# Preparing the next image's score tiles inside the routing stage, and delaying the last column folds

### What is the reference?

```python
# layer 0, per image, on the group-normalized image
Xd = X[:, :, ::2, ::2]                                   # 32x32 locations
norms = sqrt(sum(conv_W * conv_W))                       # conv_W: 3x3 patches of Xd
Wn = conv_W / maximum(norms, EPS)
scores = einsum('bpcuv,blcuv->blp', Xp, Wn)              # 1024 x 1024
yi = softmax(scores * mm * SCALE, axis=1) * mm
canvas = canvas.at[...].add(einsum('blij,blcuv->bcijuv', yi, deconv_W))
x = x + canvas[:, :, 1:1 + H, 1:1 + W] / 4.0
# layer 1
t = t + attention(_ln_t(t))                              # 4096 tokens, 4 heads
x2 = _ln_t(t)                                            # input of the gate
logits = einsum('bsd,ed->bse', x2, gate_w) + gate_b
probs = softmax(logits, axis=1)
vals, idx = top_k(probs.transpose(0, 2, 1), 8)           # 8 tokens for each of 64 experts
pooled = einsum('bked,bke->bed', gathered, topv)
# two small layers per expert, and the weighted result added back to the chosen tokens
```

### What does the change do?

The buffers that the head of the contextual attention fills (`wgt`, `e`, `stage`, `shuf`, `C`, `XT`) get fixed places outside the stages, and the routing stage is laid out around them. The head's work for the next image moves into the routing stage, and into `first_image` for image 0: the sums of squares and the weights, the parities (from ScalarE to GpSimd), the turned source, and the products of score tiles 0 and 1. The next image is loaded into the place of `rest` at the start of the routing stage, its statistics and its group normalization come ahead of the token normalization, and X is loaded a second time for the residual. The contextual attention now starts with the softmax of tiles 0 and 1. Tiles 2 and 3 are scored and turned one by one, from tile 4 on a tile is turned after the next one's scores, and the folds of the last tiles come two tiles later. The loop's last routing stage prepares image 0 again, in both kernels.

```diff
+        def gram_part(pe, pt, product, v):
+
+            wt, part = ((0, first.low_hi), (0, first.low_lo), (1, first.low_hi))[product]
+            pe.wait_ge(sem("parts_ready"), 2 if product == 1 else 1)
+            pe.wait_ge(sem("shifted_ready"), 3 * wt + v + 1)
+            if pt:
+                pe.wait_ge(sem("squares_read"), 1)
+            begin = computed_from(pt)
+            for u in range(3):
+                for n in range(begin // 4, 2):
+                    lo = max(begin, 4 * n)
+                    win = part[:, u:u + LOW, v:v + LOW].rearrange("p (q t) c -> p t q c", t=LT)[:, lo:4 * n + 4]
+                    last = nc.tensor.matmul(ps[:, 2 * pt + n, (lo - 4 * n) * P:BANK],
+                                            first.shifted[wt][v][:, pt + u, :, :].rearrange("p q c -> p (q c)"),
+                                            win, start=(product == 0 and v == 0 and u == 0), stop=(product == 2 and v == 2 and u == 2))
...
+        def read_squares(dve, chain):
+
+            dve.wait_ge(sem("squares_summed"), 1)
+            chain(nc.vector.tensor_copy(shuf[0][:, 0:2 * BANK], ps[:, 2:4, :].rearrange("p a n -> p (a n)")))
+            nc.vector.tensor_copy(shuf[0][:, 2 * BANK:PAD * PAD], ps[:, 7, 0:PAD * PAD - 2 * BANK]).then_inc(sem("squares_read"), 1)
...
+        def take_parities(pool):
+
+            pool.wait_ge(sem("parts_ready"), 1)
+            for a in range(2):
+                tiles = LT + a
+                for i in range(2):
+                    into = xs[:, a, i, 0:tiles * P].rearrange("p (t q c) -> p t q c", q=ROWS, c=LOW)
+                    for q in range(ROWS):
+                        r0 = 2 * LT * q + 1 - a
+                        ins = nc.gpsimd.tensor_copy(into[:, :, q, :], first.xg[:, r0:r0 + 2 * tiles - 1:2, i:IMG:2])
+                    ins.then_inc(sem("parity_ready"), 1)
...
                     @block.sync
                     def _(sp):
+                        following = bass.ds((b + 1) & (NIMG - 1), 1)
+                        load_image(sp, other, following)
                         sp.dma_start(t_d[bass.ds(b, 1)].rearrange("a p n -> (a p) n"), X[:]).then_inc(sem("store"), 16)
                         sp.wait_ge(sem("store"), 16)
                         sp.wait_ge(sem("ln_tr"), NC)
-                        load_image(sp, bass.ds((b + 1) & (NIMG - 1), 1))
+                        sp.dma_start(X[:], x[following].rearrange("a c h w -> (a c) (h w)")).then_inc(sem("x_back"), 16)
...
                     @block.tensor
...
                         ln_tensor(pe)
-                        ln_tensor_back(pe, tok)
-                        for g in range(NC):
-                            pe.wait_ge(sem("ln_out"), NC if g >= 4 else g + 1)
-                            nc.tensor.matmul(ps[0:E, g, :], wgT[:], xnT[:, g * BANK:(g + 1) * BANK],
-                                             start=True, stop=True).then_inc(sem("logits_ready"), 1)
-                        pe.wait_ge(sem("logits_out"), NC)
+                        pe.wait_ge(sem("ln_raw"), NC)
                         group_statistics(pe)
+                        for v in range(3):
+                            gram_part(pe, 0, 0, v)
+                        sum_squares(pe)
+                        for g in range(NC + 2):
+                            if g < NC:
+                                turn_back(g)
+                            if g >= 2:
+                                logits(g - 2)
+                        for product in range(1, 3):
+                            for v in range(3):
+                                gram_part(pe, 0, product, v)
+                        for product in range(2):
+                            for v in range(3):
+                                gram_part(pe, 1, product, v)
...
                         last.then_inc(sem("pooled_done"), 1)
+                        for v in range(3):
+                            gram_part(pe, 1, 2, v)
+                        for k in range(LT + 1):
+                            turn_source(pe, k)
 
                     @block.scalar
                     def _(act):
...
+                        group_root(act)
+                        shift_columns(act, 0)
+                        shift_columns(act, 1)
+                        for g in range(NC + 2):
+                            if g < NC:
+                                act.wait_ge(sem("ln_back"), g + 1)
+                                nc.scalar.activation(xnT[:, g * BANK:(g + 1) * BANK], ps[:, 4 + g % 2, :], ACT.Copy).then_inc(sem("ln_out"), 1)
...
+                        root_norms(act)
+                        for k in range(LT + 1):
+                            keep_source(act, k)
...
                     @block.vector
                     def _(dve):
                         chain = chain_of(dve, sem("chain_dve"))
-                        ln_vector(dve, chain, tok, st, mv, w, y, t)
+                        ln_statistics(dve, tok, st, range(NC // 2))
+                        channel_statistics(dve, chain, other)
+                        chain(ln_statistics(dve, tok, st, range(NC // 2, NC)))
+                        ln_variance(chain, st, mv, w)
+                        group_variance(dve, chain)
+                        normalize_channels(dve, chain, other)
+                        ln_normalize(dve, chain, tok, mv, w, y, t, lambda g: read_squares(dve, chain) if g == 3 else None)
...
-                        channel_statistics(dve, chain)
+                        sum_columns(dve, chain)
                         dve.wait_ge(sem("probs_ready"), 1)
...
-                        group_variance(dve, chain)
-                        normalize_channels(dve, chain)
+                        sum_rows(dve, chain)
+                        weigh_patches(dve, chain)
                         dve.wait_ge(sem("pooled_done"), 1)
...
# contextual_attention, VectorE
-                for pt in range(LT):
-                    dve.wait_ge(sem("scores_ready"), pt + 1)
...
+                for pt in range(2):
+                    weigh(pt)
+                    finish(pt)
+                for pt in range(2):
+                    fold_columns(pt)
+                for pt in range(2, 4):
+                    weigh(pt)
+                    finish(pt)
+                    fold_columns(pt)
+                for pt in range(4, 6):
+                    weigh(pt)
+                    finish(pt)
+                for pt in range(6, LT):
+                    weigh(pt)
+                    fold_columns(pt - 2)
+                    finish(pt)
+                for pt in range(LT - 2, LT):
+                    fold_columns(pt)
...
# contextual_attention, TensorE
-                for pt in range(LT):
+                turn_kept(1)
+                for pt in range(2):
                     transpose_exps(pt)
-                    if pt + 2 < LT:
-                        scores(pt + 2)
+                for pt in range(2, 4):
+                    scores(pt)
+                    transpose_exps(pt)
+                scores(4)
+                for pt in range(5, LT):
+                    scores(pt)
+                    transpose_exps(pt - 1)
+                transpose_exps(LT - 1)
```

More of the change, by code:

```diff
@@ L54 @@
 NEG = E // EG
+NX = 4 * LT + 2
+EARLY = 2
 WBUFS = 4
@@ L70, with source_tile, computed_from @@
     shifted: list
+    wgt: object
+@dataclass
+class ContextParts:
+    e: list
+    nmx: object
+    zs: object
+    rz: object
+    stage: list
+    shuf: list
+    C: list
+    XT: object
+    xs: object
+def source_tile(n):
+    if n < 4 * LT:
+        return n // (2 * LT), n // LT % 2, n % LT
+    return 1, n - 4 * LT, LT
+def computed_from(pt):
+    return pt - 1 if pt % 4 == 3 else pt
 def split_rows(ap):
@@ L287, in ln_scalar, with ln_statistics @@
                     then(g)
-        def ln_vector(dve, chain, tok, st, mv, w, y, t, then=None):
-            for g in range(NC):
+        def ln_statistics(dve, tok, st, groups):
+            for g in groups:
                 dve.wait_ge(sem("ln_raw"), g + 1)
@@ L294, in ln_vector, with ln_variance @@
                     last = nc.vector.bn_stats(st[:, 4 * g + r, :], tok[:, 4 * g + r, :])
-            chain(last)
+            return last
+        def ln_variance(chain, st, mv, w):
             for j in range(NT):
@@ L299, in ln_vector, with ln_normalize @@
             nc.vector.tensor_scalar(w[:], mv[:, :, 1], LN_EPS, None, ALU.add).then_inc(sem("ln_var"), 1)
+        def ln_normalize(dve, chain, tok, mv, w, y, t, then=None):
             dve.wait_ge(sem("ln_root"), 1)
@@ L411, in clear_margins, with channel_statistics @@
             nc.gpsimd.memset(first.sq[:], 0.0).then_inc(sem("margins"), 1)
-        def channel_statistics(dve, chain):
+        def channel_statistics(dve, chain, source):
             gst, gmv, ge2 = first.gst, first.gmv, first.ge2
@@ L418, in channel_statistics @@
                     dve.wait_ge(sem(f"x_in{k * LOADS // NC}"), 16)
```

(78 more changed lines are left out.)

277 lines of the change are left out of this document (137 added, 140 removed).

### Where does the old version spend its time?

How to read it: one execution, slowest core, us unless ns; L and a number is a source line. 1 busy time by engine, 2 the same in 40 slices (tenths; PEclk the granted TensorE clock), 3 DMA queues, 4 the chain that set the end, 5 groups by cost and what they waited for, 6 DMA issues and landing times. The chain is left out here.

```text
span 3412.2 us, 60506 instructions
## 1 busy us (share of the span) xinstructions
PE 3046.9 (89%) x25663; PEld 1390.6 (41%) x25663; DVE 2619.8 (77%) x2633; ACT 2426.5 (71%) x2974; POOL 232.5 (7%) x323
## 2 busy tenths in 40 slices
PE   4789999996978999998778999999687999999669
PEld 3644333333744333333654333333473433333345
DVE  4757899898557989988584899899675789989823
ACT  3319999995417999996533999998541999999510
POOL 1000000000000000000000000000000000000000
PEclk9899999997989999998789999999698999999779
DMA  0004565552001555554000555555100355555388
GB/s 29 1 0 87 117 129 119 125 125 81 1 0 45 125 114 128 126 117 115 14 0 1 117 126 123 121 126 108 63 1 0 81 114 126 126 117 126 85 312 338
DMA packets 66032, 325.12 MB, mean 95 GB/s; under 512 B 15488, under 2 KB 15904, under 8 KB 34512
## 3 DMA queue, kind: packets, MB, share of 16 engines
q0 software_dynamic: 36608, 251.67, 33.3%
q1 hardware_dynamic: 27984, 60.97, 5.2%
q10 hardware_dynamic: 1152, 8.39, 0.6%
HBM read 64.69 MB, written 21.43 MB: 25 GB/s over the span
## 5 line engine op out<-in xcount | busy, mean ns | idle before, releaser
L1271 DVE TENSOR_TENSOR S<-S,ring 128x2048 f32<-128x2048 f32 x736 | 1686.6, 2292 | 199.9 <-ACT ring L1250 152.5
L1250 ACT ACTIVATE ring<-ps 128x1536 f32<-128x1536 f32 x1024 | 1484.2, 1449 | 0.0
L1183 PE MATMUL ps<-ring,V 128*32 128x512 f32 x8192 | 1082.7, 604 | 12.5 <-DVE inverse_over_qlo L1279 12.5
L1248 ACT ACTIVATE ring<-ps 128x512 f32<-128x512 f32 x1024 | 613.9, 600 | 63.4 <-PE ps L1172 61.1
L1172 PEld LDWEIGHTS ps<-qhi,khi 32*128 32x128 f32 x4096 | 196.2, 182 | 873.6 <-ACT ring L1248 816.6
L1172 PE MATMUL ps<-qhi,khi 32*128 32x512 f32 x4096 | 518.8, 496 | 21.6 <-ACT ring L1248 13.3
L1172 PE MATMUL ps<-qlo,khi 32*128 32x512 f32 x4096 | 414.5, 391 | 0.0
L1172 PE MATMUL ps<-qhi,klo 32*128 32x512 f32 x4096 | 412.9, 391 | 0.0
L1183 PEld LDWEIGHTS ps<-ring,V 128*32 128x32 f32 x8192 | 165.7, 108 | 399.6 <-issue 361.7
L1157 POOL DMA_DIRECT2D M<-ring x192 | 161.4, 841 | 1450.7 <-ACT ring L1250 797.2
L849 PE MATMUL ps<-C,XT 128*128 128x512 f32 x512 | 220.8, 593 | 5.8 <-DVE C L765 5.8
(11 more groups left out here) (253 smaller groups left out, 2471.0 us busy)
## 6 DMA issues: line engine op xcount, KB each, us to landing
M<-ring POOLq DMA_DIRECT2D x224, 1024.0 KB, 7.3
W<-in_L_ffn_weight_dram POOLq DMA_DIRECT2D x16, 1024.0 KB, 8.8
W<-in_L_ffn_weight_dram SPq DMA_DIRECT2D x16, 1024.0 KB, 12.0
X<-in_x_dram SPq DMA_DIRECT2D x20, 512.0 KB, 5.7
t_scratch<-X SPq DMA_DIRECT2D x4, 2048.0 KB, 8.1
inverse_over_qlo<-zi_scratch SPq DMA_DIRECT2D x112, 64.0 KB, 4.7
tin<-t_scratch SPq DMA_DIRECT2D x3, 2048.0 KB, 12.4
out_dram<-tin ACTq DMA_DIRECT2D x6, 1024.0 KB, 3.9
```

Source lines behind the costliest of these rows:

```text
L1183: last = nc.tensor.matmul(ps[h * D:(h + 1) * D, 7, :], V[:, kt, h * D:(h + 1) * D], PR[:, t % PBUFS, h * BANK:(h + 1) * BANK], start=(kt = ...
L1248: nc.scalar.activation(PR[:, t % PBUFS, 0:BANK], ps[:, 0, :], ACT.Exp, scale=SCALE1).then_inc(sem("exp_done"), 1)
L1250: nc.scalar.activation(PR[:, t % PBUFS, BANK:H * BANK], ps[:, s:s + 3, :].rearrange("p a n -> p (a n)"), ACT.Exp, scale=SCALE1).then_inc(s ...
L1271: nc.vector.tensor_tensor(dst, dst, PR[:, t % PBUFS, :], ALU.add).then_inc(sem("tile_added"), 1)
```

### How long did it take before?

| | value |
|---|---|
| time before, median of 3 runs | 3408.56 us (3405.87 to 3413.87) |
| profiled execution, own time | 3413.97 us |
| its span | 3412.2 us |
| TensorE busy | 3046.9 us (89%) |
| VectorE busy | 2619.8 us (77%) |
| ScalarE busy | 2426.5 us (71%) |
| GpSimd busy | 232.5 us (7%) |
| mean granted TensorE clock | 0.938 |

### Did it help?

Slower: a run takes 2.8% more time than it did.

The changed kernel took 3504.7 us (median of four, 3502.7 to 3507.6) against 3409.6 us: 1.0285 times as long, 95% interval 1.0272 to 1.0297. That is 95 us slower. The prediction's sum was 61 us more than before, its stated time of 3462 us was 53 us more, and the measured time lies outside its range.

A forecast was written before the change was run, and what follows sets the result against it. Between self attentions no engine is full; a chain through all of them sets the time. Terms 21 + 24 + 16 gave 61 us slower, yet the stated time was 3462 us, with a range of 3422 to 3492.

The forecast's parts named there:

- The prediction's sum: Whole kernel: three images pay 24 us and get 17, last routing stage pays 24, image 0 loses about 16: 61 us slower.
- Direction: Whole kernel: forecast slower, chance 0.84, against same 0.06 and faster 0.1.
- Start of the token normalization: Routing stage: the next image's statistics and group normalization now stand ahead of it, counted as 13 us on VectorE.
- Start of the gate's exponentials: Routing stage: about 20 us later, after 13 us on VectorE and 6 us of first products and squares on TensorE.
- The pooling: Routing stage: 13.9 us before, perhaps 6 less at a higher clock.
- The forecast's own terms, 20 - 6 + 9: Routing stage: exponentials 20 us later, pooling perhaps 6 less, 9 of products and turned source behind; stage some 24 longer.
- The tile loop: Contextual attention: head shrinks to 12 us, saving 26; two waits of some 4.7 us come back; stage some 17 us shorter.
- The late folds: Contextual attention: the later folds end about as much behind as TensorE's two new waits, some 4.7 us each.
- The strongest way to the other side: Products keep the clock up: routing grows only 12 us, contextual saves 24, image 0 loses 5; about 3390 us; faster: 0.1.

### Why was the prediction wrong in size and right in direction?

**Main cause.** The changed kernel is 95 us slower for two reasons. The new order of the tiles in the contextual attention costs 55 us: with the old order on all three engines put back into the changed kernel it took 3449.8 us instead of 3504.7, and the new order put into the kernel before made that 79 us slower (70 by the spans of the traces). The other 40 us, 35 by the spans, come with the head that was moved into the routing stage, where it isn't hidden: a routing stage grew from 64.2 to 91.8 us, by 27.5, and with the old tile order the head's removal gives back 28.2 (a contextual stage of 79.4 us for 107.6), so three images break even. Image 0, whose preparation grew by 30 us in line ahead of the loop, nearly does too with the old tile order (27 us given back), and the last routing stage pays its 28 us for an image that is not used. Some 7 us more, in the spans, lie in self attention, whose code the change leaves alone: over 30 us at the start of its first head the granted clock was 1.00 in some passes and 0.77 in others, and the stretch took some 4.5 us more with 0.77.

**Direction.** The forecast, 3462 us in a range of 3422 to 3492 (its own sum gave 61 us more than before, 3470), said that the routing stage's growth eats what the contextual stage gains, and that the last stage and image 0 lose. Each part had the sign that was measured.

**Start of the token normalization: near.** The statistics and the group normalization of the next image, put ahead of it, were to delay it by 13 us. It began 26.4 us into the routing stage instead of 12.4, so 14.0 us later. In the kernel before this work had mostly lain under waits that the gate makes anyway.

**Start of the gate's exponentials: near.** Forecast 20 us later, measured 17.4 (48.1 us into the stage for 30.7). TensorE turned the first token group 19.4 us later, and the logits, now made between the turns, gave 2 us back.

**The pooling: the step that failed in the routing stage.** The forecast took 6 us off it for a higher clock, since TensorE has products to do right before it. It took 13.26 us, against 13.91 before, and 13.0 to 13.5 in the other three routing stages. This is the changed kernel in the first routing stage, by stretches (columns: stretch and length, busy us of TensorE, of its weight loads, of VectorE, ScalarE and GpSimd, then the granted clock, DMA share and GB/s):

```profile
860.00:877.00 17.00, 17.00 (x73) 13.63 (x72) 14.83 (x15) 10.52 (x9) 8.44 (x18) 1.00 0.00 1
877.00:880.00 3.00, 2.46 (x34) 2.07 (x32) 1.47 (x2) 2.00 (x4) 0.00 (x0) 1.00 0.84 175
880.00:893.50 13.50, 13.36 (x65) 13.36 (x66) 5.59 (x5) 4.77 (x5) 0.00 (x0) 0.53 0.19 40
893.50:900.00 6.50, 6.50 (x26) 5.69 (x26) 0.27 (x1) 0.18 (x1) 0.00 (x0) 0.66 0.00 0
```

The clock was full, 2.4 GHz, for 20 us of products and transposes; in the pooling the mean fell to 0.53, so that nearly all of it ran at the lower level of 1.2 GHz, and it was 0.66 over the products behind it. They took 6.18 us, where the pass of the same tile and shape ahead of the pooling took 4.15. The size of the miss is seen where the clock happened to stay up: with the first products moved behind the logits, one routing stage had its pooling in 7.36 us and the next one, with the same rows ahead of it, in 13.92. The forecast's own terms, 20 - 6 + 9, give 23 us, and it said 24. The missing 5.4 us of the pooling and 1.5 us more than forecast behind it stand against some 2.5 us less ahead of the exponentials, so that a stage grew by 27.5 us and not by 24: 3.5 us times four are 14 us of the error.

**The products are in the open.** Without the products of score tiles 0 and 1 in the routing stages the kernel took 3474.9 us, 7.5 us less for each stage; 18.6 of the 27.5 us in the first stage are there with next to no product to do: 13.2 us by which the pooling still starts later, and 5.4 us more behind it, with the turned source. By the rows the first part is VectorE's statistics and normalization of the next image ahead of the tokens; no run put that order back alone. Nor does it help to put the first products behind the logits: the selection then comes 3.4 us earlier and the pooling 4.4 us later, because from the logits to the pooling TensorE was already full.

**The tile loop: right in kind, mis-sized.** The forecast counted two new waits of 4.7 us, for tiles 2 and 3, which are turned straight behind their scores, and 12 us for a head that holds the softmax of tiles 0 and 1. The waits are there, 4.6 us and 4.5 us:

```profile
935.45 1.95 PE L1018 MATMUL ps<-ident,e 128*128 128x128 f32 x8 [4.61 <-DVE e L911]
...
953.07 1.97 PE L1018 MATMUL ps<-ident,e 128*128 128x128 f32 x8 [4.50 <-DVE e L911]
954.69 3.06 PE L996 MATMUL ps<-low_hi,shifted 128*128 128x512 f32 x9
```

But behind each of them TensorE also runs slower for a while, at a granted clock of 0.53 and 0.50 in the turn and 0.79 in the products behind it: turning a tile (transposing its exponentials) takes 1.95 and 1.97 us there, and 1.04 in the kernel before, and the first pass of the next scores 4.43 us for 3.68 and 3.06 for 2.54. From score tile 2 to the last fold it came to 80.6 us for 69.1, 11.5 more and not 9.4, and the head to 12.95 us and not 12. The contextual stage thus got 14 us shorter and not 17, which is 9 us of the error over three images; image 0 lost 18.4 us (29.9 - 11.5) for 16.

**What the sum left out.** 61 us forecast, 14 for the routing stages, 9 for the contextual stages and 2 for image 0 are 86. The span grew by 89.6; the remaining 3 us lie outside these stages, mostly in one self attention: from the last fold to the next routing stage it took 626.5 to 626.8 us for three images before, and 630.8 for one of them after. That one had a granted clock of 0.77 over the 30 us at the start of its first head, and the three before had 1.00. The timed difference is 95 us, since the profiled execution of the kernel before was 4.4 us above its median and that of after 1.3 us below.

**The step that was never taken.** The forecast set the new order's cost against the head's gain and called the stage 17 us shorter. It did not ask what the stage would be with the head gone and the order left alone. That was measured: 79.4 us instead of 93.6. With the old order score tile 2 can start 8.7 us into the stage, while tile 1's softmax runs beneath it, and the last fold comes 70.8 us later instead of 80.6.

**The late folds.** That the folds of the last tiles come two tiles later is neutral: 3449.4 us with them and 3449.8 without, the rest of the loop being the old one.

**The strongest way to the other side** was that a full TensorE keeps its clock up and a routing stage grows by 12 us only. TensorE and its clock were both full for 17 us, and the stage still grew by 27.5, because, as the run without them shows, 18.6 us of the growth are not those products. The contextual stage's 24 us didn't come either: it won 14.

### What carries over to other kernels?

Work moved out of a stage is gained only where its new stage has the engine idle and the chain elsewhere; measure that stage's length, not the idle share of the engine. In a pipeline of tiles keep one tile's matmuls between a tile's scores and the step that needs its softmax: finishing tile 1 ahead of score tile 2 and turning tiles 2 and 3 straight behind their scores cost 55 us over four images here, with no instruction added to that stage. A loop that prepares the next item prepares one item too many, and the more is moved into the preparation, the more that costs: 28 us here. When the time of one stage moves, look at the granted clock of the stages beside it before calling the difference an effect of the change.

### What did the runs show of the hardware?

The clock of TensorE fell while the engine was busy by the profile's record. In the pooling, 64 matmuls of 64 columns with a weight load each, it was busy 13.36 of 13.5 us at a granted clock of 0.53, straight behind 20 us at 1.00. With the first products moved behind the logits the same 64 matmuls ran once at each level, with the same instructions ahead of them:

```profile
883.00:890.50 7.50, 7.37 (x65) 7.37 (x66) 2.51 (x3) 4.76 (x5) 0.00 (x0) 1.00 0.01 2
```

```profile
1695.00:1709.00 14.00, 13.84 (x65) 13.84 (x66) 5.59 (x5) 4.79 (x5) 0.00 (x0) 0.51 0.01 1
```

A busy share near 1 thus doesn't say which level is granted, and one kernel's stages can differ by 6.5 us for this alone. The high level was the exception: in the 16 routing stages of the four kernels that had the products in their changed places, the pooling took 12.8 to 13.5 us, in the four with the first products moved 7.4 once and 13.8 or 13.9 three times, and in the 12 of the three kernels without them (or with next to none) 13.9. The Trainium skill, "TensorE: Matmul & The Clock Gate", Part 1, says that the watch which sets the clock runs freely and doesn't start anew with the kernel, so that the point of a change varies. The two stages, at different levels behind the same instructions, fit that, but don't show what set the level. Its table gives a busy engine the full clock; the pooling's rows, busy and at the lower level, do not follow that, and the measurement decides.
